# Two attention and expert layers on one core: direct SBUF transfers for the stacks, a shift added in PSUM, unread matmuls, a new order

**Trace summary.** The page is one execution under the profiler, slowest core; times in us unless marked ns, Lnnn a source line. Parts: engine busy times, 40 slices in busy tenths (PEclk is TensorE's granted clock), DMA queues, the critical chain, the costliest instruction groups (busy, mean ns, idle before and its releaser), DMA issues.

```text
span 252.4 us, 5086 instructions
## 1 busy us (share of the span) xinstructions
PE 230.7 (91%) x1764; PEld 149.5 (59%) x1764; DVE 163.3 (65%) x478; ACT 144.7 (57%) x333; POOL 58.5 (23%) x111
## 2 busy tenths in 40 slices
PE   2899989999999999999999998699899989699994
PEld 1533535644444589998699884433234435598993
DVE  5536666848995241242763467878999944987764
ACT  1612443478999674763545435446598986453651
POOL 6633936991001000010360000720000111201000
PEclk9999995979999999999999999957999999999999
DMA  6414235420333300000023100123000057000000
GB/s 183 121 34 135 82 94 185 145 68 0 87 88 85 88 0 3 0 3 3 0 53 96 42 0 0 34 58 91 14 2 3 0 160 176 4 0 0 23 1 22
DMA packets 19193, 13.77 MB, mean 55 GB/s; under 512 B 2992, under 2 KB 17376, under 8 KB 19072
## 3 DMA queue, kind: packets, MB, share of 16 engines
q1 hardware_dynamic: 18304, 13.28, 18.7%
q10 hardware_dynamic: 608, 0.13, 0.2%
q0 software_dynamic: 256, 0.04, 0.1%
HBM read 11.14 MB, written 2.23 MB: 53 GB/s over the span
## 4 chain that ended last, share of the span: by engine, by line
PE 71%; DVE 14%; ACT 5%; issue 3%; POOL 3%; SPq 2%; DMA 1%; DVEq 0%; ACTq 0%; POOLq 0%
PE SB L1557 11%; PE OB L1492 10%; DVE mx L1099 8%; PE SA L1571 5%; PE OB L1571 5%; PE SB L1475 5%; PE SB L1603 5%; PE SA L1436 5%; PE SA L1614 4%; PE SB L1469 3%; PE SA L1432 3%; PE X L1386 2%; ACT prob L839 2%; PE X L1318 2%; SPq L532 1%
## 5 line engine op out<-in xcount | busy, mean ns | idle before, releaser
L1099 DVE TENSOR_REDUCE mx<-SA 128x1 bf16<-128x512 f32 x128 | 80.5, 682 | 16.9 <-PE SA L1436 9.3
L839 ACT ACTIVATE prob<-SB 128x512 f32<-128x512 f32 x128 | 68.6, 603 | 18.5 <-PE SB L1475 11.7
L900 ACT ACTIVATE prob<-SB,b1T 128x256 f32<-128x256 f32 x64 | 26.6, 471 | 27.3 <-PE SB L1557 27.2
L1492 PE MATMUL OB<-prob,V 128*32 128x256 f32 x512 | 39.2, 411 | 0.1
L1557 PE MATMUL SB<-hT,w1s 128*128 128x256 f32 x128 | 33.4, 386 | 0.1
L1436 PE MATMUL SA<-K,Q 64*128 64x512 bf16 x112 | 27.1, 409 | 2.8 <-DVE mx L1099 1.2
L1475 PE MATMUL SB<-Q,K 64*128 64x256 bf16 x224 | 26.4, 286 | 2.5 <-ACT prob L839 2.5
L1557 PEld LDWEIGHTS SB<-hT,w1s 128*128 128x128 f32 x128 | 22.0, 190 | 3.8 <-ACT prob L900 1.2
L664 POOL TENSOR_SCALAR vareps<-mv 128x2 f32<-128x2 f32 x10 | 1.9, 190 | 96.4 <-DVE mv L991 96.2
L1492 PEld LDWEIGHTS OB<-prob,V 128*32 128x32 f32 x512 | 12.9, 113 | 14.7 <-issue 8.6
L911 ACT ACTIVATE prob<-SB,e1T 128x256 f32<-128x256 f32 x32 | 14.7, 471 | 11.4 <-PE SB L1603 10.5
(11 more groups left out here) (243 smaller groups left out, 312.4 us busy)
## 6 DMA issues: line engine op xcount, KB each, us to landing
w1s<-in_L_ffn_w_dram SPq DMA_DIRECT2D x8, 256.0 KB, 2.9
w2s<-in_L_ffn_w_dram SPq DMA_DIRECT2D x8, 256.0 KB, 3.2
K<-k_dram SPq DMA_DIRECT2D x18, 64.0 KB, 2.3
Q<-q_dram SPq DMA_DIRECT2D x18, 64.0 KB, 2.3
e1w<-in_L_ffn_eW_dram SPq DMA_DIRECT2D x1, 960.0 KB, 5.4
e2w<-in_L_ffn_eW_dram SPq DMA_DIRECT2D x1, 960.0 KB, 7.4
q_dram<-qp SPq DMA_DIRECT2D x12, 64.0 KB, 1.5
k_dram<-kp SPq DMA_DIRECT2D x6, 128.0 KB, 1.7
```

The source lines that it names most:

```text
L839: act.activation(prob[:, g % 2, 2 * (i % 2) + a, 2 * u:2 * u + 2, :].rearrange("p k q -> p (k q)"), SB[n % 3][:, :], ACT.Exp).then_inc(s_e ...
L900: last = act.activation(hid[:, n % 2, c, :], SB[q][:, (c % 2) * NQ:(c % 2 + 1) * NQ], ACT.Gelu, bias=b1T[:, e * FC + c:e * FC + c + 1])
L1099: dve.tensor_reduce(mx[:, g % 2, r, at:at + 1], SA[SCORE_BANK[n]][:, :], AX, ALU.max).then_inc(s_sa_max, 1)
L1492: last = pe.matmul(OB[32 * j:32 * j + 32, 0:NQ], V[n][:, b, kt, first:first + 32], prob[:, gg % 2, j, kt, :], start=(kt == 0), stop=(kt == ...
```

**Starting point.**

| | us |
|---|---|
| median of 3 runs | 263.73 (254.25 to 266.18) |
| profiled execution | 254.25 |
| its span | 252.4 |
| TensorE busy | 230.7 (91%) |
| VectorE busy | 163.3 (65%) |
| ScalarE busy | 144.7 (57%) |
| GpSimd busy | 58.5 (23%) |
| chain that ended last | PE 71%, DVE 14%, ACT 5%, issue 3%, POOL 3% |

**Computes.**

```python
x = x + L0_xattn(layernorm(x), ctx, ctx)   # 16 heads of width 8, softmax(q k / sqrt(8)) v, biases
x = x + L0_ffn(layernorm(x))               # top 1 of 8 experts, 128 -> 512 -> 128, exact GELU
x = x + L1_xattn(layernorm(x), ctx)        # 16 query heads, 8 key heads; inputs RMS-normed and
                                           # quantised to 8 bits, weights ternary; layer norm of the result
x = x + L1_ffn(layernorm(x))               # shared + top 3 of 15 experts, 128 -> 128 -> 128, ReLU
```

**Modification.** Each part goes straight from its split buffer to the two or three groups of rows that hold it, without DRAM. Kp and Qp move out of K and Q into buffers that are free then. For groups 0 and 1 the shift is no longer a row moved by a transfer: `max_rows` projects the queries again and adds the negated maxima in the same PSUM bank, and one copy out of it gives Qp. The scale of q moves into the padded weight, the bias columns come from one matmul. 16 unread matmuls on a zeroed tile stand ahead of the first real one. The q1 stage (norm, then RMS norm) folds both scales into one power on GpSimd. A one-column GELU, the store by row halves and a new order of all steps (shown in part) complete it.

```diff
-K_PART = (0, 0, 0, 1, 1, 2)
-Q_PART = (0, 1, 2, 0, 1, 0)
+K_ROWS = ((0, 1, 2), (3, 4), (5,))
+Q_ROWS = ((0, 3, 5), (1, 4), (2,))
+PRODUCTS = 6
...
-PROLOGUE = [('load_small', 3), ('constants',), ('ctx_turn', 0), ('zeros', 0, 0), ('keys_ones', 0, 0)]
-BETWEEN = [('end0', 1), ('kproj', 1, 1), ('scores', 9, 1), ('stats', 'q1', 1), ('scores', 9, 2)]
+PROLOGUE = [('spin',), ('warm', 1), ('warm', 13), ('warm', 2), ('constants',), ('warm', 6), ('warm', 9), ('load_expert', 7),
+    ('zeros', 1, 1), ('warm', 10), ('stats', 'q0', 0), ('warm', 7), ('warm', 14), ('warm', 11), ('warm', 3),
+    ('warm', 8), ('norm', 'q0', 0), ('warm', 4), ('zeros', 0, 0), ('warm', 5)]
+BETWEEN = [('kproj', 1, 1), ('scores', 9, 2)]
...
-    (-2, 0): [('stats', 'q0', 0), ('norm', 'q0', 0)],
...
+    (-2, 0): [('warm', 16), ('ctx_turn', 0)],
+    (-2, 1): [('turn', 'q0', 0), ('w0_turn', 0), ('pad_bias',), ('pkproj', 0), ('pqproj', 0)],
+    (-2, 2): [('keys_ones', 0, 0), ('values_ones', 0), ('stats', 'q0', 1), ('w0_turn', 1), ('scores', 0, 0),
+        ('pkproj', 1), ('qproj', 0, 0), ('norm', 'q0', 1), ('scores', 0, 1), ('load_expert', 6), ('pqproj', 1),
+        ('load_small', 1), ('scores', 0, 2), ('values_ones', 1), ('ctx_measure',), ('kproj', 0, 0),
+        ('turn', 'q0', 1), ('scores', 0, 3)],
+    (-2, 3): [('vproj', 0, 0), ('scores', 1, 0), ('zeros', 0, 1), ('qproj', 0, 1)],
+    (-1, 0): [('max_rows', 0)],
+    (-1, 1): [('scores', 1, 1)],
+    (-1, 2): [('load_small', 3)],
+    (-1, 3): [('ctx_turn', 1), ('scores', 1, 2)],
+    (0, 0): [('kproj', 0, 1), ('scores', 1, 3)],
+    (0, 1): [('scores', 2, 0)],
+    (0, 2): [('scores', 2, 1), ('keys_ones', 0, 1), ('ctx_quant',), ('max_rows', 1), ('scores', 2, 2)],
+    (0, 3): [('vproj', 0, 1), ('scores', 2, 3), ('zeros', 1, 0)],
...
+    (-1, 1): [('end0', 0), ('stats', 'q1', 0), ('norm', 'q1', 0), ('kproj', 1, 0), ('logits0', 1)],
+    (0, 0): [('quant', 'q1', 0)],
+    (1, 0): [('turn', 'q1', 0)],
+    (1, 1): [('qproj', 1, 0)],
+    (3, 1): [('scores', 8, 0)],
+    (4, 0): [('scores', 8, 1)],
+    (4, 1): [('scores', 8, 2)],
+    (5, 1): [('scores', 8, 3)],
+    (6, 0): [('scores', 9, 0)],
+    (6, 1): [('max_rows', 8), ('scores', 9, 1)],
+    (7, 1): [('gate_exp0', 1)],
...
+    (8, 0): [('scores', 9, 3), ('bias0', 1), ('end0', 1)],
+    (8, 1): [('stats', 'q1', 1), ('scores', 10, 0), ('norm', 'q1', 1), ('vproj', 1, 0)],
+    (8, 2): [('max_rows', 9), ('values', 8, 0), ('quant', 'q1', 1), ('values', 8, 1)],
+    (8, 3): [('vproj', 1, 1), ('scores', 10, 1), ('values', 8, 2), ('turn', 'q1', 1), ('scores', 10, 2)],
+    (9, 0): [('scores', 10, 3), ('qproj', 1, 1)],
...
-        def read_stack(engine, dst, row_parts, dram, written, slots, done):
-
-            for part in range(3):
-                engine.wait_ge(written[part], 16)
-                for row in (j for j, p in enumerate(row_parts) if p == part):
-                    engine.dma_start(dst[row:P:8, slots].rearrange("e s c -> e (s c)"),
-                                     dram[part, :, slots].rearrange("e s c -> e (s c)")).then_inc(done, 16)
...
-            def write_part(parts, part, dram, written):
-
-                sp.dma_start(dram[part].rearrange("e s c -> (e s) c"), parts[:, part, :]).then_inc(written[part], 16)
+            def stack_part(parts, part, rows, dst, done):
+
+                for row in rows[part]:
+                    sp.dma_start(dst[row:P:8, :, :], parts[:, part, :]).then_inc(done, 16)
...
                 if kind == "kproj":
                     _, n, b = step
+                    sp.wait_ge(s_zeros[n][b], 2)
                     for part in range(3):
                         sp.wait_ge(s_kp[n][b], part + 1)
-                        write_part(kp[0:P // (n + 1), part_buffer(step), :, :], part, k_dram[n][b], s_kwr[n][b])
+                        stack_part(kp[0:P // (n + 1), part_buffer(step), :, :], part, K_ROWS, K[n][:, b, :, :], s_kst[n][b])
                 elif kind == "qproj":
                     _, n, b = step
+                    sp.wait_ge(s_zeros[n][b], 2)
                     for part in range(3):
                         sp.wait_ge(s_qp[n][b], part + 1)
-                        write_part(qp[:, part_buffer(step), :, :], part, q_dram[n][b], s_qwr[n][b])
-                elif kind == "kstack":
-                    _, n, b = step
-                    sp.wait_ge(s_zeros[n][b], 2)
-                    read_keys(sp, n, b, 0)
-                elif kind == "qstack":
-                    _, n, b = step
-                    sp.wait_ge(s_zeros[n][b], 2)
-                    read_queries(sp, n, b)
-                elif kind == "max_rows":
+                        stack_part(qp[:, part_buffer(step), :, :], part, Q_ROWS, Q[n][:, b, :, :], s_qst[n][b])
...
+                    if g < EARLY:
+                        act.activation(Qp[:, g, :], xbank(step)[:, 0:NQ], ACT.Identity,
+                                       bias=bcol[:, EARLY + g:EARLY + g + 1]).then_inc(xdone(step), 1)
+                        continue
...
+                elif kind == "gelu_table":
+                    act.activation(spare[:, :], ident[:, 0:1], ACT.Gelu)
...
+                elif kind == "spin":
+                    dve.memset(spin[:, :], 0.0).then_inc(s_spin, 1)
...
+                    if stage == "q1":
+
+
+                        dve.wait_ge(s_stats, nth("stats", stage, b))
+                        for r in range(R):
+                            last = dve.tensor_scalar(hn[:, b, r, :], src[:, b, r, :], mv[:, b, r, 0:1], None, ALU.subtract)
+                        last.then_inc(s_norm, 1)
+                        dve.wait_ge(s_norm, nth(*step))
+                        then(dve.tensor_reduce(amax[:, b, :], hn[:, b, :, :], AX, ALU.max, apply_absolute_value=True))
+                        continue
...
+                if step == AFTER_WARM:
+                    pe.wait_ge(s_ident, 1)
+                if kind == "warm":
+                    if step == WARM[0]:
+                        pe.wait_ge(s_spin, 1)
+                    if SCHEDULE.index(step) > SCHEDULE.index(("values", 0, 0)):
+                        pe.wait_ge(s_y0, B * E0 * R)
+                    pe.matmul(OB[:, 0:NQ], spin[:, 0:P], spin[:, :], start=True, stop=True)
...
-                    for n in range(2):
-                        for g in range(EARLY):
-                            last = pe.matmul(xbank(step)[:, EARLY * n + g:EARLY * n + g + 1], brow[:, n, g, :], ident[0:1, 0:1],
-                                             start=True, stop=True)
-                    last.then_inc(xfull(step)[0], 1)
+                    pe.matmul(xbank(step)[:, 0:2 * EARLY], brow[:, :], ident[0:2 * EARLY, 0:2 * EARLY], start=True,
+                              stop=True).then_inc(xfull(step)[0], 1)
...
+                    if g < EARLY:
+                        fill(step)
+                        pe.matmul(xbank(step)[:, 0:NQ], wpad[:, 1, g, :], hT[:, 0, :], start=True, stop=False)
+                        pe.wait_ge(s_sa_max, 8 * (g + 1))
+                        if g == 0:
+                            pe.wait_ge(s_ident, 2)
+                        for r in range(R):
+                            last = pe.matmul(xbank(step)[:, r * P:(r + 1) * P], mxp[:, g, r, :], negident[:, :],
+                                             start=False, stop=(r == R - 1))
+                        last.then_inc(xfull(step)[0], 1)
+                        continue
```

More of the change, by code:

```diff
@@ L53, in shift_at @@
 def shift_at(g):
-    return sum(16 if h < EARLY else 32 for h in range(g % 2, g + 1, 2))
+    return 16 * sum(h >= EARLY for h in range(g % 2, g + 1, 2))
 def value_head(layer, s):
@@ new lines @@
+    (-2, 3): [('vproj', 0, 0), ('scores', 1, 0), ('zeros', 0, 1), ('qproj', 0, 1)],
[7 more added lines that the diff above has]
+    (0, 3): [('vproj', 0, 1), ('scores', 2, 3), ('zeros', 1, 0)],
+    (1, 0): [('scores', 3, 0), ('values', 0, 0), ('max_rows', 2), ('values', 0, 1), ('scores', 3, 1),
+        ('load_small', 0)],
@@ L122 @@
[L122 to L130, removed]
+    (4, 3): [('scores', 6, 3), ('out_turn', 0, 0, 0)],
@@ new lines @@
+    (5, 0): [('scores', 7, 0), ('load_expert', 1), ('values', 4, 0), ('max_rows', 6)],
+    (5, 1): [('values', 4, 1), ('scores', 7, 1)],
+    (5, 2): [('load_expert', 2), ('out_turn', 0, 0, 1)],
+    (5, 3): [('scores', 7, 2), ('values', 4, 2), ('values', 4, 3), ('residual',)],
+    (6, 0): [('scores', 7, 3), ('att_turn', 0, 0), ('values', 5, 0), ('load_expert', 5), ('values', 5, 1),
+        ('max_rows', 7)],
+    (6, 1): [('values', 5, 2), ('bias_turn',), ('wg_norm',)],
+    (6, 2): [('values', 5, 3)],
@@ L131 @@
+    (6, 3): [('out_proj', 0, 0), ('values', 6, 0)],
+    (7, 0): [('values', 6, 1), ('wg_turn',)],
+    (7, 1): [('stats', 'f0', 0), ('w1_turn',)],
+    (7, 2): [('values', 6, 2), ('values', 6, 3)],
+    (7, 3): [('norm', 'f0', 0), ('turn', 'f0', 0), ('values', 7, 0), ('values', 7, 1), ('gelu_table',), ('red0', 0),
+        ('values', 7, 2), ('values', 7, 3)],
```

(105 more changed lines are left out.)

189 lines of the change are left out of this document (65 added, 124 removed).

**Effect.** Change in run time: -3.9%.

| | before | changed |
|---|---|---|
| median of 12 runs | 258.75 us (251.59 to 266.18) | 243.24 us (241.06 to 247.12) |
| ratio, 95% interval | | 0.9612 (0.9563 to 0.9662) |
| profiled execution | 254.25 us | 244.43 us |
| span | 252.4 us | 242.6 us |

The ratio leaves out the executions of the kernel before that lie some 10 us above the others, so it is nearer to 1 than the two medians are.

A forecast was written before the change was run, and what follows sets the result against it. Nothing binds throughout: TensorE at start-up and in expert layers, VectorE's maxima and ScalarE's exponentials in attention. 254.25 - 4 - 4 - 4 - 1 is about 241, put at 242 us for slower runs; range 233 to 254.

The forecast's parts named there:

- the turn to layer 1: Between 162 and 170 us: the new order moves the second q1 norm behind scores, drops its sum of squares; about 4 us.
- the expert layers: Expert layers: they lose perhaps 1 us with table loads.
- The stack term: Attention 0: direct transfers remove 3 to 4 us of wait idling TensorE, and 2 us of lowered clock behind it.
- The start term: Start-up, 7 to 19 us: matmuls from time zero give full rate when the first input lands; about 4 us.
- The other side: New TensorE gaps bring half rate at three places, 4 us each; row maxima hide the rest; 262 us; within 2%: 0.07.

The follow-up runs named there:

- 268.01 us: Slowest execution of the kernel before with only 16 unread matmuls added ahead of its first real one; 254.64 to 268.01 us, median 262.87.
- the 266.26 us execution: Profiled execution of the kernel before with the direct transfers alone; its four executions took 246.34, 249.09, 260.41 and 266.26 us, ratio 0.9781.

**Why the prediction was right.**

The forecast was 242 us and the median came to 243.24. That the two lie so close is in part luck. The forecast took four terms off the profiled 254.25 us, 4 us each for the start, the stacks and the turn to layer 1 and 1 us for the expert layers, and so came to 241; it added 1 us for slower executions. The profiled execution fell by 9.8 us of those 13, to 244.43. The median fell by 15.5 us, since the long executions of the kernel before did not come back, and for that the sum held no term. With the direct transfers and the single bias matmul alone in the kernel before, five of twelve executions took 242.57 to 245.42 us, but long ones remained and the median was 248.55.

**The main cause.** The stacks no longer wait for a trip through DRAM. With that trip alone put back the changed kernel took 261.49 us instead of 243.24, so that nothing of the gain was left. TensorE stood from about 29.6 to 32.92 us for the keys and then had a granted clock of 0.50 until about 63.7 us. With the same trip but 44 unread matmuls in the wait the kernel took 251.66 us and the clock behind the wait stayed at 1.00 until 48 us. So the half rate that followed an idle TensorE cost at least 9.8 us; the wait, the later stacks and a smaller dip of the clock share the other 8.4. That is the price in the new order, which asks for the stack early. In the old order the direct transfers and the single matmul for the bias columns gave executions down to 242.57 us, where the kernel before had none under 248.21. With the transfers alone the two lower of four executions took 246.34 and 249.09 us and the interval of the ratio reached 1, so that they are faster by themselves there is not shown.

**The stack term** (3 to 4 us of wait and 2 us of clock behind it) was the right mechanism with its parts mis-sized. In the kernel before TensorE's wait for the keys was 1.23 us, and half rate behind it lasted from about 36.7 to 43.5 us; the clock of 0.58 from 36 to 40 us is 1.00 after. From the first exponential to the layer-0 experts the time fell from 56.2 to 53.2 us. Together with the 1.6 us of the start that brought the layer-0 experts forward by 4.7 us, where the prediction counted 7 and its sum took off 8.

**The start term was the step that failed.** It said that unread matmuls from time zero would have TensorE at full rate when the first input lands, and keep half of 10 us, about 4 us. In the profiled execution they did the first: the transposes at 4.75 us took 0.66 us instead of 1.09. They did not keep it: TensorE was busy only 1.90 of the 4 us from 4 to 8, and the granted clock was 0.50 from 8 to 16 us. Nor is the first certain: in the kernel with the stacks through DRAM the same unread matmuls stood ahead and the transposes took 1.12 us. The first scores came 2.7 us sooner, of which 1.5 is the bias columns (1.86 to 0.38 us), which the prediction had not counted. Without the unread matmuls the changed kernel took 243.96 us, 0.7 us more, and with 24 more in the gaps 241.99, 1.25 us less; both lie within the spread of the changed kernel (241.06 to 247.12), so no worth of either is shown. What varies is when full rate comes: with one order of steps and the same 16 unread matmuls the first exponential came at 29.20, 26.52 and 26.24 us in three executions, with none at 28.65 and with 40 at 26.08. On the start the Trainium skill, "TensorE: Matmul & The Clock Gate", section Part 1, says that the default state is throttled and activity releases it. The traces agree in so far as the transposes took 0.66 us behind unread matmuls and 1.09 without; the 1.12 us in the other execution shows that the same matmuls were not always enough.

**The turn to layer 1** was forecast at 4 us, between 162 and 170 us where the second q1 norm stood, and the expert layers at 1. The sum of the two was about right, but most of it came at another place. From the first layer-0 expert matmul to the first exponential of layer 1 the time fell from 71.1 to 67.6 us, and from there to the first routed expert from 55.7 to 54.4. The 3.5 us are the new order's: with the old list of steps that stretch took 71.1 us again, with all else of the change, with that less the unread matmuls, and with the transfers and the bias matmul alone. So the early table load and the shorter q1 chain, which two of these kernels had, did not shorten it. The new order puts the bias and the residual of the second half of the experts behind the first exponential of layer 1, which now comes 1.65 us after the last layer-0 expert matmul and came 4.26 us after it before. The power that the second q1 norm needs, in the timelines of the kernel before and of the changed one from 145 to 172 us:

```profile
159.65 1.15 POOL L710 TENSOR_TENSOR kp<-kr,kp 64x512 bf16<-64x512 f32 x1
...
161.16 0.71 POOL L665 TENSOR_TENSOR rstd<-vareps,expo 128x2 f32<-128x2 f32 x1
```

```profile
155.32 0.70 POOL L647 TENSOR_TENSOR rstd<-vareps,expo 128x2 f32<-128x2 f32 x1
```

Before, this power stood in GpSimd behind the split of the keys and VectorE waited 0.83 us for it; now VectorE takes maxima meanwhile. By the medians the new order as a whole is worth about 2 us, since with the old list of steps and all else of the change the kernel took 245.15 us.

**What the sum did not contain.** Seven of twelve executions of the kernel before took 257.5 us or more and none of the changed kernel did; that is the difference between the 15.5 us of the median and the 9.8 of the profiled executions. No long execution of the kernel before was profiled. In two of variants, 266.26 and 268.01 us, TensorE was at half rate until about 55 us, and the layer-0 experts began 13.1 us later than in the 254.25 us execution. The unread matmuls don't end the long executions (alone in the kernel before: five of six at 261.59 us or more), nor do the direct transfers and the bias matmul (four of twelve above 258). Everything but the order had none in four, and everything but the order and the unread matmuls none in six. If the share were still four in twelve, six without a long one would come by chance in 9% of such series and ten in 2%, an estimate from those counts. Which of the remaining parts it is stays open: the shift added in PSUM, the scaled weight, the q1 chain and the early table load were not run singly.

**The other side** (gaps of TensorE with half rate at three places, 262 us) did not come: behind the start the changed kernel's clock fell below 1.00 only at the turn to layer 1, to 0.82 and 0.75. That it was near is shown by the kernel with the stacks through DRAM, which landed at 261.49 us by one such wait and the half rate behind it, in the main.

**What to carry to other kernels.**

Price a wait of TensorE by what runs behind it as well: here 3 us of waiting were followed by 30 us at half rate, and filling the wait with unread matmuls took 9.8 us back without shortening the transfer. Before a start is credited to unread matmuls, look at more than one execution of it: here the same steps reached their first exponential between 26.24 and 29.20 us. Compare kernels mark by mark: the stretch that stays at 71.1 us under every variant but the new order names the part that shortened it. Read the rate from the duration of one shape in two places, because the shown clock can be full where the matmuls take double.

**What had not been expected.**

The granted clock is shown as 1.00 from the start of the kernel before until 36 us, though its 128x512 pairs took 2.08 us at 10.09 and 1.12 at 20.67. The first clock record in that trace is a rise to full rate at 19.6 us, and in the 266.26 us execution, which was at half rate until then, at 55.5 us; the view shows 1.00 ahead of it. In the 266.26 us execution TensorE is shown as busy in all of 16 to 56 us. A full stretch of matmuls was thus not always followed by full rate. The Trainium skill, "TensorE: Matmul & The Clock Gate", section "Seeing it yourself", warns that the clock's events in a trace can be unreliable. No run here shows that: from the first record on, these two traces' records agree with the durations, and what misleads is the full rate shown ahead of it. The same page, section "What's actually happening", puts the cost of the ramp under 1% of a typical span. Here the 266.26 us execution with the long ramp was 20 us above the lowest of its kernel, 8%, and its layer-0 experts began 13.1 us behind those of the kernel before; the measurement decides.
